# Full expert tiles first, one rest table, a first panel by values, and other orders between the layers

### Which function is being tuned?

```python
x = x + _L0_gnn_ref(_layernorm(x), adj, W, a)      # x 4096 x 128, adj 4096 x 4096
x = x + _layernorm(x) @ weight.T + bias
x = x + _L1_gnn_ref(_layernorm(x), adj, W, a)
x = x + _L1_ffn_ref(_layernorm(x), Wg, bg, bias, W1, b1, W2, b2)

# attention, both layers (slope 0.01 and 0.2)
h = node @ W
e = leaky_relu((h @ a[:128])[:, None] + (h @ a[128:])[None, :])
att = softmax(where(adj > 0, e, -inf), axis=1)     # layer 0: h + att @ node; layer 1: att @ h

# experts: 8 of 128 -> 256 -> 128, the best 2 of each token
topk_vals, topk_idx = top_k(x @ Wg + bg + bias, 2)
combine = one_hot(topk_idx) weighted by softmax(topk_vals)
y = relu(x @ W1[e] + b1[e]) @ W2[e] + b2[e]        # for every expert e
out = sum_e combine[:, e] * y[e]
```

### Which lines change?

The first part of the experts' work takes 32 tiles that are certainly full, without a table of where rows end; all other tiles of the seven routed panels, 31, follow from one table with 16 segments (what is left of an expert's first-part tiles, then its later ones). The rows of an expert lie in one area in place of two. There are 16 groups (32 + 31 tiles) in place of 18 (47 + 23), in another order of units. In each layer's first panel TensorE goes through a chunk by value, then block; before, by block with both values together. The bias additions of panels 1 to 7 wait for the last panel's sums. The column exponentials and the factors from them come ahead of the row exponentials' arguments.

```diff
+ROUTED = PANELS - 1
+PART_PANELS = (range(FIRST), range(FIRST, ROUTED))
+ALL_TILES = 2 * ROUTED * SUB + E - 1
+TAKEN = 2 * FIRST * SUB - E
+PART_TILES = (TAKEN, ALL_TILES - TAKEN)
+MIXED = 2 * FIRST * SUB + E - 1 - TAKEN
 PART_GROUPS = tuple((n + SUB - 1) // SUB for n in PART_TILES)
-PART_ROWS = tuple(E * (n + P) + E * P for n in PART_TOKENS)
-PART_BASE = (0, PART_ROWS[0])
+EXPERT_ROWS = ROUTED * PW + P
+ALL_ROWS = E * EXPERT_ROWS + E * P
 TILE_BASE = (0, SUB * PART_GROUPS[0])
 SLOT_TILES = SUB * sum(PART_GROUPS)
 ROWS_KEPT = 3
 SLOT_GROUPS = sum(PART_GROUPS)
 GROUPS_FIRST = PART_GROUPS[0]
-A_BACK = (21, 22, 23, 24, 25)
-UNITS = (0, 1, 2, 3, 4, 5, 6, 7, -1, 8, -2, 9, -3, 10, -4, 11, 12, 13, -5, 14, 15, -6, 16, 17, -7, -8)
+GROUPS_MIXED = GROUPS_FIRST + (MIXED + SUB - 1) // SUB
+A_BACK = (22, 23)
+UNITS = (0, 1, 2, 3, 4, 5, 6, 7, -1, -2, -3, -4, -5, 8, 9, 10, 11, -6, 12, 13, 14, -7, 15, -8)
...
+        def count_tiles(into, counts, most, link):
+            link(nc.vector.tensor_tensor(more[:, :, 0:most], per_tile(counts).to_broadcast((P, E, most)),
+                                         per_expert(iota_m[:, 0:most]).to_broadcast((P, E, most)), ALU.is_gt))
+            link(nc.vector.tensor_reduce(into, more[:, :, 0:most], AX.X, ALU.add))
...
+                link(nc.vector.tensor_tensor(count_e, next_row_of, first_row, ALU.subtract))
+                link(nc.vector.tensor_scalar(above_e, count_e, 1.0 - P, None, ALU.add))
+                count_tiles(tiles_e, above_e, FIRST * SUB, link)
...
+        def left_over(link):
+            cols = slice(0, TAKEN)
+            count_tiles(seg_start[:, E:2 * E], count_e, FIRST * SUB, link)
+            link(nc.vector.tensor_tensor(above_e, tiles_to[:, 0:E], tiles_e, ALU.subtract))
+            nc.vector.tensor_scalar(above_e, above_e, float(TAKEN), None, ALU.min)
+            link(nc.vector.tensor_scalar(tiles_to[:, 0:E], tiles_to[:, 0:E], float(TAKEN), None, ALU.min))
+            link(nc.vector.tensor_tensor(seg_start[:, 0:E], tiles_to[:, 0:E], above_e, ALU.subtract))
+            nc.vector.tensor_tensor(seg_tiles[:, 0:E], seg_start[:, E:2 * E], seg_start[:, 0:E], ALU.subtract)
+            nc.vector.tensor_scalar(keep_i[:, cols].bitcast(I32), expert_f[:, cols], 0.0, -1.0, ALU.mult, ALU.add)
+            link(nc.vector.tensor_scalar(spill_i[:, cols], expert_f[:, cols], 0.0, None, ALU.mult))
...
+        def rest_table(link):
+            n = PART_TILES[1]
+            cols = slice(TILE_BASE[1], TILE_BASE[1] + n)
+            shape = (P, n, 2 * E)
+            def tiles_of_experts():
+                link(nc.vector.tensor_tensor(seg_rows[:, 0:E], next_row_of, first_row, ALU.subtract))
+                nc.vector.tensor_copy(seg_rows[:, E:2 * E], seg_rows[:, 0:E])
+                count_tiles(tiles_e, seg_rows[:, 0:E], ROUTED * SUB, link)
+                link(nc.vector.tensor_tensor(seg_tiles[:, E:2 * E], tiles_e, seg_start[:, E:2 * E], ALU.subtract))
+                link(nc.vector.scalar_tensor_tensor(upto, order16, 0.0, per_expert(seg_tiles)
+                                                    .to_broadcast((P, 2 * E, 2 * E)), ALU.is_ge, ALU.mult))
+                link(nc.vector.tensor_reduce(tiles_to, upto, AX.X, ALU.add))
...
+            def rows():
+                link(nc.vector.tensor_tensor(past_n[:, 0:n], past[:, 0:n], per_expert(seg_start).to_broadcast(shape),
+                                             ALU.mult))
+                link(nc.vector.tensor_reduce(start_f, past_n[:, 0:n], AX.X, ALU.add))
+                link(nc.vector.tensor_tensor(place_f[:, cols], place_f[:, cols], start_f, ALU.add))
+                link(nc.vector.scalar_tensor_tensor(row_i[:, cols], place_f[:, cols], float(P), row_f[:, cols],
+                                                    ALU.mult, ALU.add))
+                nc.vector.sem_inc(table_ready, 1)
+            def ends():
...
                         pool.wait_ge(turned_done, step[0, c] + 1)
+                        if c == 1:
+                            pool.wait_ge(before.summed_used, PANELS + 1)
                         if c == PANELS - 1:
...
-                act.wait_ge(args_ready, 1)
+                act.wait_ge(arg2_ready, 1)
...
-                nc.vector.tensor_scalar(warg[:, 2, :], S12[:, 1, :], smax[:, 1:2], None, ALU.subtract)
+                nc.vector.tensor_scalar(warg[:, 2, :], S12[:, 1, :], smax[:, 1:2], None, ALU.subtract)\
+                    .then_inc(arg2_ready, 1)
                 nc.vector.tensor_scalar(warg[:, 0, :], S12[:, 0, :], smax[:, 1:2], 1.0 - alpha,
                                         ALU.add, ALU.mult).then_inc(warg0, 1)
+                if layer == 0:
+                    add(PANELS - 1)
+                    dve.wait_ge(kept, 16 * 2)
+                for m in range(2):
+                    dve.wait_ge(exps_ready, m + 1)
+                    if layer == 1:
+                        nc.vector.scalar_tensor_tensor(VF[:, m], BD[:, m], V_SCALE * LOW, rstd[:], ALU.mult, ALU.mult)\
+                            .then_inc(factors_ready, 1)
+                    else:
+                        nc.vector.tensor_scalar(BD[:, m], BD[:, m], V_SCALE * LOW, None, ALU.mult)\
+                            .then_inc(factors_ready, 1)
                 dve.wait_ge(warg0, 1)
                 nc.vector.tensor_scalar(warg[:, 1, :], warg[:, 0, :], -1.0, 0.0, ALU.mult, ALU.min).then_inc(warg0, 1)
                 dve.wait_ge(warg0, 2)
                 nc.vector.tensor_scalar(warg[:, 0, :], warg[:, 0, :], 0.0, None, ALU.min).then_inc(args_ready, 1)
-                if layer == 0:
-                    add(PANELS - 1)
-                    dve.wait_ge(kept, 16 * 2)
-                dve.wait_ge(exps_ready, 2)
-                if layer == 1:
-                    nc.vector.scalar_tensor_tensor(VF, BD[:], V_SCALE * LOW, rstd[:].rearrange("p (o t) -> p o t", o=1)
-                                                   .to_broadcast((P, 2, TILES)), ALU.mult, ALU.mult)\
-                        .then_inc(factors_ready, 1)
-                else:
-                    nc.vector.tensor_scalar(BD[:], BD[:], V_SCALE * LOW, None, ALU.mult).then_inc(factors_ready, 1)
-                dve.wait_ge(factors_ready, 1)
-            return Node(warg, s1_T, exps_ready, s1T_in)
+                dve.wait_ge(factors_ready, 2)
+            return Node(warg, s1_T, args_ready, exps_ready, s1T_in)
...
+                        low_part(dve, 0, (1,))
                         dve.wait_ge(m1_ready, 1)
...
+                def first_panel():
+                    for j in range(PANELS):
+                        for m in range(2):
+                            pe.wait_ge(v_low, 2 * j + 1 + m)
+                            pe.wait_ge((m1_ready, masks_ready)[m], j + 1)
+                            for ib in range(SUB):
+                                if j == 0 and m == 0:
+                                    pe.wait_ge(acc_out, ib + 1)
+                                lhs = ring[j % 2][m].bitcast(F8).rearrange("p (i s) -> p s i", s=SUB)
+                                for s in range(SUB):
+                                    last = nc.tensor.matmul(acc(ib, m), lhs[:, s, ib * P:ib * P + P],
+                                                            V[m][:, SUB * j + s, :], start=(j == 0 and s == 0),
+                                                            stop=(j == PANELS - 1 and s == SUB - 1))
+                                if m == 1 and j == PANELS - 1 and ib < SUB - 1:
+                                    last.then_inc(acc_done, 1)
+                        last.then_inc(masks_used, 1)
...
-                over(pe, 0, PANELS, pe_panel)
+                first_panel()
+                over(pe, 1, PANELS, pe_panel)
...
                 act_gate(0, 0, (3,)).then_inc(gates_last, 1)
+                act.wait_ge(node.args_ready, 1)
                 nc.scalar.activation(AC[:], node.warg[:, 0:2, :], ACT.Exp).then_inc(node.exps_ready, 1)
...
+                early = SUB * GROUPS_MIXED
+                eng.wait_ge(y_sent[part], 16 * (early, SLOT_TILES - early - SUB + tiles_of(SLOT_GROUPS - 1))[part])
...
-                pad_experts(sp, 0)
                 for k in range(ROWS_KEPT):
                     sp.wait_ge(sent[k], 16 * 2 * SUB * len(range(k, FIRST, ROWS_KEPT)))
-                sp.wait_ge(padded, 16 * (2 + E))
                 sp.wait_ge(table_ready, 1)
                 load_rows(0)
-                pad_experts(sp, 1)
+                pad_experts(sp)
                 for k in range(ROWS_KEPT):
                     sp.wait_ge(sent[k], 16 * 2 * SUB * len(range(k, PANELS - 1, ROWS_KEPT)))
                 sp.wait_ge(table_ready, 2)
-                sp.wait_ge(padded, 16 * (2 + 2 * E))
+                sp.wait_ge(padded, 16 * (1 + E))
                 load_rows(1)
                 bring_back(sp, 0, PART_PANELS[0])
...
-                            in_=y_rows(g)[:, s, :], in_offset=None).then_inc(y_sent[part_of(g)], 16)
```

(138 more changed lines are left out.)

57 lines of the change are left out of this document (23 added, 34 removed).

### What did one profiled run look like?

One profiled execution on the slowest core, in us unless ns is written; L12 is line 12 of the kernel. 1 busy time (PEld: TensorE's weight loads), 2 busy tenths in 40 slices (PEclk: granted clock), 3 DMA queues, 4 the chain that ended last, 5 costly groups with the idle time before them and its releaser, 6 DMA issues.

```text
span 688.2 us, 17177 instructions
## 1 busy us (share of the span) xinstructions
PE 615.7 (89%) x5932; PEld 529.7 (77%) x5932; DVE 567.1 (82%) x1441; ACT 463.6 (67%) x738; POOL 291.5 (42%) x411
## 2 busy tenths in 40 slices
PE   3648899999999999795999999999999989999980
PEld 2637788888888888694788888888888877778860
DVE  5899988998988987899988878797989887657493
ACT  2979878777786884359876665756667456655641
POOL 3721344343443410220031136455474527777772
PEclk9969999999999999998999999999999999999995
DMA  9976777989989810000060041003100226351445
GB/s 165 102 78 60 78 64 77 102 77 92 76 80 96 75 22 0 0 2 18 1 79 17 1 118 52 21 28 93 33 24 9 63 67 152 107 136 60 146 146 167
DMA packets 48946, 47.87 MB, mean 70 GB/s; under 512 B 7493, under 2 KB 42133, under 8 KB 48885
## 3 DMA queue, kind: packets, MB, share of 16 engines
q0 software_dynamic: 22464, 25.08, 32.3%
q1 hardware_dynamic: 25078, 20.18, 12.3%
q10 hardware_dynamic: 1344, 1.84, 1.0%
HBM read 84.74 MB, written 12.66 MB: 142 GB/s over the span
## 4 chain that ended last, share of the span: by engine, by line
PE 65%; DVE 9%; POOL 8%; issue 7%; DMA 5%; ACT 4%; SPq 1%; POOLq 0%; DVEq 0%; ACTq 0%
PE PS L1394 57%; POOL ys L1741 7%; PE PS L1799 2%; DMA raw<-in_adj 2%; PE PS L870 2%; PE PS L1825 1%; ACT work L272 1%; DVE work L1217 1%; DVE V L1224 1%; DMA X<-in_x 1%; DVE work L1252 1%; PE PS L1421 1%; DVE X L982 1%; DVE turned L237 1%; DVE work L264 1%
## 5 line engine op out<-in xcount | busy, mean ns | idle before, releaser
L1394 PE MATMUL PS<-V,work 128*128 128x258 f16 x4048 | 456.6, 274 | 22.9 <-DVE work L1257 13.2
L1394 PEld LDWEIGHTS PS<-V,work 128*128 128x128 fp8e4 x4048 | 393.2, 98 | 84.4 <-issue 30.3
L272 ACT ACTIVATE work<-s_row,s_big 128x512 uint8<-128x512 f32 (+1 forms) x270 | 213.3, 861 | 75.0 <-DVE work L1252 65.6
L264 DVE TENSOR_SCALAR work<-s_row,neg_s 128x512 uint8<-128x512 f32 (+1 forms) x242 | 139.2, 576 | 0.0
L1252 DVE TENSOR_TENSOR work<-mask,work 128x512 uint32<-128x512 uint32 x128 | 88.4, 691 | 52.2 <-PE PS L1394 38.5
L228 POOL DMA_DIRECT2D raw<-in_adj x128 | 70.9, 559 | 108.2 <-DVE turned L237 88.6
L1274 DVE TENSOR_TENSOR work<-mask,work 128x512 uint32<-128x512 uint32 x126 | 91.5, 726 | 0.1
L1595 POOL TENSOR_TENSOR work<-work 128x258 f32<-128x258 f32 x56 | 45.6, 825 | 71.3 <-ACT work L1439 67.9
L602 POOL DMA_INDIRECT xs<-mask x56 | 61.3, 1095 | 29.1 <-issue 15.2
L1439 ACT ACTIVATE work<-PS,AC 128x258 f32<-128x258 f32 x128 | 52.0, 474 | 25.6 <-PE PS L1394 21.7
L246 ACT ACTIVATE mask<-turned 128x2048 uint16 (+2 forms) x36 | 61.6, 1713 | 9.8 <-DVE turned L237 9.8
(11 more groups left out here) (228 smaller groups left out, 572.8 us busy)
## 6 DMA issues: line engine op xcount, KB each, us to landing
raw<-in_adj POOLq DMA_DIRECT2D x128, 128.0 KB, 6.3
mask<-xs SPq DMA_DIRECT2D x70, 64.5 KB, 1.9
s_row<-s_rows SPq DMA_DIRECT2D x14, 256.0 KB, 3.7
V<-ys SPq DMA_DIRECT2D x7, 512.0 KB, 5.7
X<-in_x SPq DMA_DIRECT2D x8, 256.0 KB, 5.0
mask<-in_L_ffn_W SPq DMA_DIRECT2D x2, 1024.0 KB
out_x<-X ACTq DMA_DIRECT2D x28, 64.0 KB
xs<-raw SPq DMA_DIRECT2D x2, 516.0 KB
```

The lines of the kernel that those rows point to most:

```text
L264: last = nc.vector.tensor_scalar(gate8[j % 2][:, :, s], s1_row[:, w % 2, :], neg_s2[:, SUB * j + s:SUB * j + s + 1], float(ONE_BYTE), ALU. ...
L272: last = nc.scalar.activation(gate8[j % 2][:, :, s], s1_row[:, w % 2, :], ACT.Relu, scale=BIG, bias=s2_big[:, SUB * j + s:SUB * j + s + 1])
L1394: last = nc.tensor.matmul(acc(ib, m), lhs[:, s, ib * P:ib * P + P], V[m][:, SUB * j + s, :], start=(j == 0 and s == 0), stop=(j == PANELS ...
```

### How fast was the old version?

| what | value |
|---|---|
| time, median of 3 runs | 689.7 us |
| the profiled execution: its own time, its span | 689.89 us, 688.2 us |
| busy: PE, DVE, ACT, POOL | 615.7, 567.1, 463.6, 291.5 us |
| PE busy, first 60 us | 32.91 us |
| PE busy, 60 to 285 us | 219.14 us |
| PE busy, 285 to 330 us | 33.84 us |
| PE busy, 375 to 585 us | 202.70 us |
| PE and POOL busy, 600 to 660 us | 59.56 and 45.55 us |
| PE busy, 660 to 688.2 us | 9.65 us |

### What happened to the run time?

About level: a run takes 0.29% more time than it did.

The changed kernel takes 691.53 us (median of 9 runs, 690.82 to 693.87), the kernel before 690.15 us beside it (9 runs, 689.14 to 690.58). The ratio is 1.0029, with a 95% interval of 1.0017 to 1.0040: slightly slower, where 675.3 us was forecast.

A forecast was written before the change was run, and what follows sets the result against it. The prediction took GpSimd's gapless scatters to set the end of the experts' stage. Its terms, 8.9 + 2.5 + 0.8 + 2.2 = 14.4 us, gave 675.3 us, between 671.5 and 681.0, with a 0.94 chance of faster.

The forecast's parts named there:

- seven scatters less: Experts' stage, GpSimd: one padded table of 63 tiles for 47 + 23 removes 7 scatters of 1.27 us, saving 8.9 us.
- Later units take about 4 us a group, and the results of group 8 are there near 624 us: Experts' stage, TensorE: about 4 us a group against GpSimd's 5.1 for four tiles; group 8 in PSUM near 624.
- a close fit: Experts' stage: group 8's results due near 624 us, GpSimd reaching them at 626.6, so it should run on without a hole.
- The rival that I named: Experts' stage: second part's rows reach TensorE some 25 us late through VectorE's table work; about 700 us; chance of slower 0.04.
- Three combinations move into time in which VectorE waited anyway: End of experts' stage: three panels' combinations move behind the last unit, where VectorE waited for the last scatters; no cost counted.
- The front: Node and attention stages: bias additions 2.5 us, factors first 0.8 and first panel by values 2.2, together forecast at 5.5 us.
- Bias additions behind the last sums: Between the layers: GpSimd's four bias additions, moved behind VectorE's sums, give back about 2.5 of the 3 us stretched.
- Factors first: Attention, both layers: two or three 0.2 us operations leave the way of the exponentials; 0.4 us a layer, 0.8 in all.
- First panel by values: Each layer's first panel: only half a chunk (1.84 us) stays behind the last mask; 1.1 us a layer after drains, 2.2 together.

### Why was the prediction wrong?

The forecast was 675.3 us, the measured time 691.53.

**The main cause.** In the experts' stage GpSimd, which issues one scatter for each tile of results, was to stay fed, so that seven scatters less would be 8.9 us less. It did not stay fed: TensorE delivers the groups too slowly in the new stage, because its instruction stream, which loads expert columns into registers and takes addresses from them, needs about 5.4 us for a group between two groups. GpSimd had nothing to scatter for 11.9 us of the profiled execution. With the column loads left out (each group then takes a fixed expert's weights, all matmuls kept) such groups took 3.35 us, GpSimd had no hole, and the changed kernel took 679.14 us in place of 691.53. The same edit beside the old units and tables took 686.33 us, against 686.89 without it: there TensorE's pace was hidden behind GpSimd's queue of work. So the pace became the limit only through the new experts' stage. The 12.4 us that the edit gave back hold two things that no run separates: groups stand in rows where dense units (one expert over all of panel 7, at fixed addresses) stood between them before, and each column load took longer than before.

**"Later units take about 4 us a group, and the results of group 8 are there near 624 us": this step failed.** Group 8's results were copied out of PSUM at 629.7 us, and its scatters began at 630.79, 6.2 us after GpSimd ran dry. Three things were wrong in it:

- The pace. In the kernel before, a group right behind a dense unit took 3.5 to 4.2 us, and the later rows of two or three groups 3.9 to 4.5 each. That does not hold for four in a row: the first eight groups of the same trace already showed about 5 us (4.86 to 5.14 where no other work stood between).
- The hand-over. I let a group's results come right behind its own hidden layer, though the program puts the next unit's hidden layer between.
- The start. The sum lets the whole stage begin 5.5 us earlier and keeps all distances within it. TensorE got to the end of its first eight groups only 0.35 us earlier (603.74 against 604.09), since these groups took 43.45 us in place of 39.9; with the old experts' stage behind the same node and attention changes they took 39.7. By an estimate from these numbers this accounts for 3.7 of the 8.0 us that GpSimd lacked up to group 8. Why the same column loads take longer in the new stage (gaps of 0.80 to 0.95 us, at most 0.33 before) stays open.

Group 12's scatters came 3.6 us late, behind two more groups in a row. That it was "a close fit" was seen and then given too little weight.

**The rival that I named**, rows of the second part arriving late through VectorE's extra work on the table, does not explain the long hole: with one dense unit fewer ahead of group 8 it shrank from 6.48 to 1.83 us. It is not wholly absent either. The addresses for groups 8 to 11 were ready at 626.28 us, 2.0 us after GpSimd ran dry, and the 1.83 us that were left in the other order ended with VectorE's addresses. Moving dense units between the groups did not help as a whole (695.11 us), since it moved the holes: what counts is how much TensorE work stands ahead of each group in sum. In that order, turning each group's rows one group earlier gave back 3.1 us (692.04 us).

**The sum of the stage**, from the two profiled executions: the stage started 3.84 us earlier; from first to last scatter it took 2.10 us more, although seven scatters fewer were to take 8.9 less; and 2.74 us more passed behind the last scatter. -3.84 + 2.10 + 2.74 = +1.0 us of span.

**"Three combinations move into time in which VectorE waited anyway": wrong in part.** VectorE worked on panels 2 to 5 from 672.5 to 681.5 us, and ScalarE, which issues the stores in order, could issue those of panels 2 to 4 only as they were done, and those of panel 7 behind them. That lasted until 683, so ScalarE began the weighting of panel 6 only 10.4 us after the last scatter's start, not 7.75. Issuing panel 7's stores earlier gave 690.80 us, a gain of 0.7 that its interval does not separate from none; the rest of the 2.7 us is read from the trace and was not tried.

**The front (the node and attention changes) had the right sign and about half of its size.** With it alone the kernel took 686.89 us beside 689.73, so 2.8 us less (1.5 to 3.5 by the interval); 5.5 us had been forecast. The trace of the whole change starts the experts' stage 3.84 us earlier, but 1.0 us of that is no gain of the change. It appears at one wait of VectorE for the adjacency rows' transfer, in layer 0 behind the first panel. VectorE's timeline, before and after:

```profile
99.03 1.25 DVE L237 STREAM_TRANSPOSE turned<-raw 128x1024 uint32<-128x1024 uint32 x1 [1.74 <-DMA raw<-in_adj]
```

```profile
97.94 1.25 DVE L244 STREAM_TRANSPOSE turned<-raw 128x1024 uint32<-128x1024 uint32 x1 [0.74 <-DMA raw<-in_adj]
```

In the seven traces with the changed front this wait is 0.74 to 1.87 us long, with layer 0 the same in all. What is left, by the shift of single rows between the traces before and after:

- Bias additions behind the last sums: 2.2 us (the scaling before the maximum moved from 311.20 to 307.94, 3.26 us, of which 1.09 were there before the last sums); forecast 2.5. An operation of VectorE with two inputs in SBUF fell from 1.21 to 0.35 us once GpSimd's addition was away. The Trainium skill, page "VectorE: DVE Perf Modes", section "Two Vector instructions with no wait between them", calls the interface through which the second SBUF input is read shared with GpSimd; the trace agrees, since the operations that take one input from PSUM kept 1.12 us for four beside the same additions.
- Factors first: 0.44 us in layer 1. In layer 0 VectorE was 0.25 us earlier at first (41.92 to 41.67), but only 0.07 us six microseconds on (48.09 to 48.02). Forecast 0.8 together.
- First panel by values: nearly nothing. In layer 0 the whole shift behind the first panel was 0.08 us (the row at 89.71 came at 89.63), in layer 1 the shift grew by 0.1. Forecast 2.2: this term was mis-sized. In layer 1 TensorE began the panel 5 us earlier (314.33 against 319.30), 3.7 of them from what stood ahead of it. But VectorE's 4.0 us a chunk set the pace in both kernels, and of the little that was gained the drains, now bunched behind the last half, took back a part: ScalarE's first one was 3.91 us earlier, its last 3.83.

### What carries over to other kernels?

An engine that never waits hides the pace of the one that feeds it. Before work is taken off it, write down for each hand-over when the feeder delivers and when the consumer asks; a saving counts only as far as the feeder's slack goes, and its pace must be read from rows in the same neighbourhood (groups in a row, not groups between cheap units).

In this kernel, groups with column loads took 3.5 to 4.3 us right behind a unit with fixed addresses and about 5 us (before) or 5.3 to 5.7 (after) in a row of four or more. So look at what stands ahead of register work before it is moved. Turning rows one group ahead also helped here (3.1 us); that both work by giving TensorE's instruction stream a lead is the reading that fits, and was not shown by itself.

A shift of a row between two traces is a gain only if it isn't a wait that differs from one execution to the next: compare several traces, and the medians.

### What did the runs show of the hardware?

With register loads in the stream, groups of 60 matmuls between two other groups took 5.3 to 5.7 us in the changed kernel and about 5 us in the kernel before; with fixed addresses, 3.35 us in both. Between a group's second and third tile, where the next group's columns are loaded, PE showed gaps of 0.8 to 0.95 us in the changed kernel. A tile's seven matmuls behind such a gap took 0.62 us, against 0.39 in groups behind dense units. The Trainium skill, page "Perfetto Trace Analysis", section "Sequencer Loop", says that a sequencer pushes engine instructions into a queue and executes control instructions itself. By that rule register work delays later matmuls only when the queue has run empty, and the trace agrees: behind dense units the same matmuls ran at 0.39 us a tile, without a gap of that size. Which part of the 2 us falls to the loads and which to forming addresses was not tried.

Indirect scatters on GpSimd mostly started 1.26 to 1.28 us apart when there was work for them, with 0.96 us busy and 0.30 us between, in every kernel; a few were busy for longer, up to 1.54 us in the kernel before.
